# An eight-core decoder step: the opening in a new order, and another chain behind attention

## The chip, the cores and the metric

One Trainium2 chip; the kernel runs on 8 of its cores. The metric is the device time of the slowest core, in microseconds (us). A core has five engines with an instruction queue each: TensorE (PE; its weight loads are listed as PEld), VectorE (DVE), ScalarE (ACT), GpSimd (POOL) and SyncE (SP, which here only issues DMAs). Sixteen DMA engines per core carry the transfers.

## The reference

Batch 8, 256 tokens, width 128. Two decoder layers of three residual blocks each; ahead of each block the activations are layer-normed.

```
x += minGRU(norm(x))                # gates k = W x + b; log-space scan over tokens; Wd      (768 gate rows)
x += cross_attention(norm(x), ctx)  # 16 heads of width 8, + (-log(dist + 1e-9)) * |scale|, softmax over 256 keys
x += moe(norm(x))                   # 8 experts, top 2, capacity 641 pairs per expert, ranked over ALL 2048 tokens
x += gated_linear_attention(norm(x))# 16 heads, S_t = g_t S_(t-1) + k_t v_t
x += mlstm(norm(x), ctx)            # 4 heads of width 32, exp gates, a decay matrix per head
x += moe(norm(x))                   # 8 experts, top 2, no capacity
```

The capacity of the first MoE couples the batch rows: a token's pair is dropped when 641 pairs of earlier rows and tokens have gone to that expert.

## The kernel before, in words

**Work and slots.** Each core finishes one batch row, its own. For the ranks it needs every row's choice of experts, and computes the minGRU and the cross-attention of all 8 rows itself, its own row first. These are the 8 *slots*, 0 to 7. A slot's attention is 16 *units* (two heads by one tile of 128 queries): score products (L897), a DVE operation that adds the distance bias and takes the row maximum (L1378), exp on ACT (L693), transposes on PE (L916), copies of them by ACT and DVE (L680), and the weighing of the values (L938). Slot 0's result becomes x; of the others only routing logits are kept.

**Order.** Every engine's instructions are written out in one fixed order. Generators (`rnn`, `proj`, `attention`, `outcome`, `own_route`, `first_moe`) yield a place, counted in slots (`rnn_at`, `proj_at`, `unit_at`, `out_at`, `own_at`, `moe_at`), and `course` merges them by place; semaphores hold the engines together. The rnn and the projections of slot k+1 and later lie between the units of an earlier slot. What comes ahead of slot 0's first scores is called the *opening* here: norm (L1229), turn (L815), gates (L836), tanh (L649), scan, rnn output (L845), norm, keys (L859), values (L862), queries (L874), slots 0 and 1 side by side.

**The scores' operands.** q and k are cut in three bf16 parts each (`PARTS`), so that a product over 72 rows (9 pairs of parts by head width 8) gives fp32 scores. Rows have to change partitions for it, and go through DRAM in `bounce_qk`: q in five blocks and k in three are written (L453 to L455, 512 KB together), then read by six DMAs of 24 rows of 8 KB (L462) into `qr` and `kr`, 72 rows each, 1180 KB a slot. The cutting is copy, subtract, copy, subtract: all on DVE for slot 0 (L1326, L1333, L1336), subtractions on POOL for the others (L559, L562). SP issues loads and these in a fixed order too; each slot's write waits for the slot before to be read, and its read for the buffer's scores to be done.

**Fillers.** `keep_clock(n)` (L810) issues n products of a zero tile (two passes of 256 columns each) into a bank not used at the time; they compute nothing.

**Behind attention.** `combine`: with the last slot's choice (`sel_other`, L1444) PE counts ranks by products with a triangle (`earlier`) and with ones, in fp32, eight columns each (L1041 to L1053); DVE cuts the gates by the capacity (L1508) and adds five experts weighed by the gates (L1517), ACT weighs three more (L740) and POOL adds these up (L593), DVE adds both to x (L1521). `middle` is linear attention, where eight scans (L1554) carry the state with the decay `gT` from SBUF, and then the mLSTM: products of q and k (L1120, L1121), filler, the gates' row chain on DVE (L1573 to L1583), the decay matrices (L1136), weighing (L1141 to L1143). `tail` is its norm, and `second_moe` has ups L1170 and downs L1001.

## Time and profile before

| | us |
|---|---|
| median of 3 runs | 357.32 (357.12 to 358.37) |
| the profiled execution | 359.26 |
| span of its slowest core, core 7 | 357.2 |
| spans of the eight cores | 353.4 to 357.2 |
| busy on the page's core: PE, DVE, ACT, POOL | 315.8, 240.5, 241.7, 72.0 |

The span goes from a core's first instruction to its last; the execution's own time is some 2 us longer. Times below are on core 7, from its span's start. On core 7 slot 0's scores start at 44.17, slot 1's at 68.19, the last slot's bias operation ends at about 257, and the first MoE's combine ends at about 274.7.

### The profile page before, as it was taken

Reading aid. Unit: us, or ns where it says so; the run is one execution under the profiler, and the core shown is the slowest. Engines: PE = TensorE matmul, PEld = TensorE weight load, DVE = VectorE, ACT = ScalarE, POOL = GpSimd, SP = SyncE. Lnnn points to the kernel's source line nnn. Section 1 sums busy time; section 2 is a strip of 40 time slices with the busy share of each in tenths; the row PEclk is TensorE's granted clock in tenths of the full one; section 3 lists DMA queues with packets and bytes.
Section 4 is the critical chain, followed back from the end, with each engine's and each line's share of the span. In section 5 each row is a group of like instructions: output and inputs, shape, how many; then the busy total and the mean of one; then the engine's idle time right before and its main releaser. Section 6 shows DMA issues by size and latency. Waiting matters only on the chain.

```text
span 356.4 us, 8323 instructions; the slowest of 8 cores (353.4 to 357.2 us)
## 1 busy us (share of the span) xinstructions
PE 315.8 (89%) x2788; PEld 253.2 (71%) x2788; DVE 240.5 (67%) x973; ACT 241.7 (68%) x559; POOL 72.0 (20%) x96
## 2 busy tenths in 40 slices
PE   4864598999999999999999999999979887878996
PEld 3643475787677877877877877788758665657996
DVE  4266468869989969979969877766736684454212
ACT  1573059999999899899899899988932304305351
POOL 4141231241350250241241140000002220120000
PEclk9688559999999999999999999999976999559999
DMA  7702707916727425506106016840300000000000
GB/s 210 236 18 71 162 4 164 291 46 162 172 60 158 127 59 135 150 26 148 25 24 153 20 34 157 241 121 2 118 4 0 0 0 2 0 0 0 4 0 15
DMA packets 26114, 29.56 MB, mean 83 GB/s; under 512 B 2764, under 2 KB 21460, under 8 KB 24792
## 3 DMA queue, kind: packets, MB, share of 16 engines
q1 hardware_dynamic: 26072, 29.03, 31.7%
q8 instruction: 22, 0.36, 0.4%
q14 instruction: 20, 0.16, 0.2%
HBM read 24.70 MB, written 4.33 MB: 81 GB/s over the span
## 4 chain that ended last, share of the span: by engine, by line
PE 60%; DVE 16%; ACT 9%; issue 8%; DMA 4%; POOL 1%; SPq 1%; DVEq 0%; ACTq 0%; POOLq 0%
PE bank L916 12%; PE bank L1001 8%; PE bank L938 8%; PE bank L836 6%; PE bank L897 5%; ACT prob L693 4%; PE bank L1170 4%; PE bank L1020 3%; DMA kr<-bounce_k 2%; PE bank L845 2%; PE bank L815 2%; PE bank L810 2%; DVE mix L1274 2%; ACT pT L680 1%; DVE n_rnn_xn L1229 1%
## 5 line engine op out<-in xcount | busy, mean ns | idle before, releaser
L693 ACT ACTIVATE prob<-mix,mneg 128x256 f32<-128x256 f32 x256 | 120.4, 512 | 7.4 <-DVE mneg L1378 7.3
L1378 DVE CUSTOM_DVE_ANT_0 mix<-bank,nb 128x256 f32<-128x256 f32 x256 | 97.3, 419 | 21.3 <-PE bank L897 14.9
L916 PE MATMUL bank<-rnn_pack,prob 128*128 128x128 f32 x512 | 81.2, 281 | 0.1
L680 ACT COPY pT<-bank 128x512 f32<-128x512 f32 x112 | 65.1, 581 | 4.9 <-PE bank L916 4.4
L916 PEld LDWEIGHTS bank<-rnn_pack,prob 128*128 128x128 f32 x512 | 57.4, 142 | 14.8 <-issue 11.8
L897 PE MATMUL bank<-kr,qr 72*128 72x256 bf16 x256 | 50.1, 279 | 2.5 <-DMA kr<-bounce_k 2.3
L938 PE MATMUL bank<-pT,v_pad 128*32 128x128 f32 x1024 | 41.2, 278 | 3.1 <-ACT pT L680 3.0
L938 PEld LDWEIGHTS bank<-pT,v_pad 128*32 128x32 f32 x1024 | 24.3, 109 | 18.7 <-issue 10.6
L836 PE MATMUL bank<-n_rnn_xnT,rnn_pack 128*128 128x256 f32 x96 | 31.6, 440 | 1.8 <-ACT n_rnn_xnT L635 0.9
L897 PEld LDWEIGHTS bank<-kr,qr 72*128 72x128 bf16 x256 | 25.2, 101 | 9.6 <-DMA kr<-bounce_k 2.7
L1001 PE MATMUL bank<-w_down,hid 128*128 128x128 f32 x256 | 31.2, 276 | 0.0
L1001 PEld LDWEIGHTS bank<-w_down,hid 128*128 128x128 f32 x256 | 30.2, 192 | 0.7 <-issue 0.3
L810 PE MATMUL bank<-idle_zeros 128*128 128x256 f32 x78 | 24.3, 474 | 3.9 <-DVE mstat L1632 2.7
L649 ACT ACTIVATE mix<-bank,b_rnn_half 128x256 f32<-128x256 f32 x48 | 21.0, 477 | 8.6 <-PE bank L836 8.6
L810 PEld LDWEIGHTS bank<-idle_zeros 128*128 128x128 f32 x78 | 18.6, 247 | 7.6 <-DVE mstat L1632 2.8
L836 PEld LDWEIGHTS bank<-n_rnn_xnT,rnn_pack 128*128 128x128 f32 x96 | 18.4, 222 | 5.3 <-ACT mix L649 1.9
L1378 DVE DVE_READ_ACCUMULATOR2_ANT mneg<- 128x1 f32 x256 | 21.4, 84 | 0.0
L792 ACT ACTIVATE hid<-bank,later_pack 128x256 f32<-128x256 f32 x32 | 13.1, 475 | 11.9 <-PE bank L1170 11.7
L635 ACT COPY n_rnn_xnT<-bank 128x256 f32<-128x256 f32 x10 | 3.8, 380 | 22.2 <-PE bank L815 22.2
L1659 DVE SCALAR_TENSOR_TENSOR x_e<-bank,gate,x_e 128x128 f32<-128x128 f32 x16 | 4.9, 346 | 20.2 <-PE bank L1001 20.2
L559 POOL TENSOR_TENSOR mix<-mix,qk_p 128x512 f32<-128x512 f32 x7 | 8.1, 1160 | 48.0 <-DVE qk_p L1326 48.0
L845 PE MATMUL bank<-rnn_pack,mix 128*128 128x128 f32 x64 | 10.0, 303 | 8.2 <-DVE mix L1285 8.2
(251 smaller groups left out, 475.2 us busy)
## 6 DMA issues: line engine op xcount, KB each, us to landing
qr<-bounce_q SPq DMA_DIRECT2D x24, 192.0 KB
kr<-bounce_k SPq DMA_DIRECT2D x24, 192.0 KB
w_up<-in_w_up SPq DMA_DIRECT2D x8, 512.0 KB, 8.0
w_down<-in_w_down SPq DMA_DIRECT2D x8, 512.0 KB, 10.4
nb<-in_dist SPq DMA_DIRECT2D x8, 256.0 KB, 6.5
bounce_q<-qk_p SPq DMA_DIRECT2D x8, 192.0 KB, 2.6
bounce_k<-qk_p SPq DMA_DIRECT2D x8, 192.0 KB, 3.0
later_pack<-in_later_pack SPq DMA_DIRECT2D x1, 1028.5 KB
```

What stands on the lines that cost most here:

```text
L649: last = nc.scalar.activation(dst[:, e], gate_bank(k, g)[:, e * S:(e + 1) * S], ACT.Tanh, bias=b_rnn_half[:, g * EH + e:g * EH + e + 1], s ...
L680: nc.scalar.copy(pT[:, unit % PT_RING], bank[TURN + unit % 2][:]).then_inc(pT_act.sem, 1)
L693: last = nc.scalar.activation(prob[:, unit % PROB_RING, j], sc[:, unit % SC_RING, j], ACT.Exp, scale=-1.0, bias=mneg[:, k % 2, col:col + 1])
L810: nc.tensor.matmul(bank[idle][:, 0:S], idle_zeros[:, 0:P], idle_zeros[:], start=True, stop=True)
L836: last = nc.tensor.matmul(gate_bank(k, g)[:, half(e)], w_rnn[:, c * P:(c + 1) * P], n_rnn.xnT[:], start=True, stop=True)
L845: last = nc.tensor.matmul(bank[RNN][:, tok(n)], hT[:, e, tok(n)], wd_rnn[:, e], start=(e == 0), stop=(e == EH - 1))
L897: last = nc.tensor.matmul(bank[SCORE + unit % 2][:, half(j)], qr[:, k % 2, h, tok(qt)], kr[:, k % 2, h, :], start=True, stop=True)
L916: last = nc.tensor.transpose(bank[TURN + unit % 2][:, tok(NT * j + kt)], prob[:, unit % PROB_RING, j, tok(kt)], ident[:])
L938: last = nc.tensor.matmul(bank[VALUE][g * GROUP:(g + 1) * GROUP, to:to + P], window, pT[:, unit % PT_RING, tok(NT * j + kt)], start=first, ...
L1001: last = nc.tensor.matmul(to[:, tok(n)], hid[:, e % HID_RING, c, tok(n)], w_down[:, e, c], start=(c == 0), stop=(c == FC - 1))
L1170: last = nc.tensor.matmul(bank[2 * (e % 2) + c2][:, half(c)], w_up[:, e, f:f + P], n_moe.xnT[:], start=True, stop=True)
L1378: last = nc.vector.tensor_tensor_reduce(sc[:, unit % SC_RING, j], bank[SCORE + unit % 2][:, j * S:(j + 1) * S], nb[:, k, qt], 1.0, BIG, AL ...
```

## The change

It has four parts. (1) The opening is written out by hand in `opening()` of each engine: POOL's memsets first; k projected, cut, written and read ahead of q; q cut and written part by part and read in two halves of the heads; fillers 8, 4, 10 and 3 calls long in place of 5, 5 and 2; the loads in smaller packs and in another order; slot 1's rnn earlier in it (`SECOND_RNN`), slot 1's projections 0.24 slot later. (2) In every slot q has three blocks in DRAM and k five, and the six reads become two, by a pattern of three times 24 rows (`spread`). (3) Behind attention the ranks known by then are counted early, in bf16, with a filler; two bf16 products of 16 columns follow the last choice, behind a filler of 8 calls; the gates are cut by one DVE operation; PE adds ACT's three experts, by products with the identity. (4) The decay of linear attention lies in PSUM (`decay_l`), with other key banks and one wait; the filler ahead of the mLSTM's decay matrices has 10 calls for 5, and the tail's have 5 and 9 for 7. The core of the diff:

```diff
-RNN_AHEAD = (0.65, 0.10, -0.01)
-PROJ_AHEAD = (-0.05, -0.01, -0.08)
+RNN_AHEAD = (None, None, -0.01)
+PROJ_AHEAD = (None, -0.25, -0.08)
...
+OPENING_US, SLOT_US = 29.0, 27.0
+
+SECOND_RNN = {0.05: 7.6, 0.08: 7.7, 0.11: 7.8, 0.19: 10.5, 0.22: 9.7, 0.25: 11.3, 0.27: 11.8, 0.285: 12.2, 0.3: 8.9,
+              0.36: 17.0, 0.375: 17.4, 0.42: 12.7, 0.435: 13.1, 0.45: 17.9, 0.465: 18.3, 0.55: 15.4, 0.565: 15.8,
+              0.6: 19.2, 0.615: 19.6, 0.75: 22.2, 0.76: 22.7, 0.61: 23.2, 0.01: 23.9, 0.5: 24.6, 0.8: 25.7, 0.89: 26.9,
+              0.99: 17.95, 0.97: 18.9}
...
+        def open_at(us):
+            return (us - OPENING_US) / SLOT_US
...
-        KEY_BANKS, QUERY_BANKS = (3, 4, 0, 1), (5, 6, 2, 5)
...
+        KEY_BANKS, QUERY_BANKS = (3, 4, 3, 1), (5, 6, 2, 5)
...
+            def spread(bounce, shift, h0=0, h1=H):
+
+                return bass.AP(bounce.tensor, h0 * S, [[shift * P * S, PARTS], [H * S, PARTS * HD], [1, (h1 - h0) * S]])
+
+            def k_to_dram(arrived):
+                sp.dma_start(bounce_k[0:PARTS].rearrange("a p t -> p a t"), qk_p[:, 1]).then_inc(arrived, 16)
+                sp.dma_start(bounce_k[PARTS:].rearrange("a p t -> p a t"), qk_p[:, 1, 0:PARTS - 1]).then_inc(arrived, 16)
...
+                sp.wait_ge(parts_ready.sem, k)
+                if k == 1:
+                    sp.wait_ge(first_qr[0], 32)
+                    sp.wait_ge(first_qr[1], 16)
+                else:
+                    sp.wait_ge(qr_in.sem, qr_in.at(k - 2, qr_in.per))
+                sp.dma_start(bounce_q.rearrange("a p t -> p a t"), qk_p[:, 0]).then_inc(bounced.sem, 16)
+                k_to_dram(bounced.sem)
+                sp.wait_ge(bounced.sem, bounced.at(k - 1, 48))
                 if k >= 2:
                     sp.wait_ge(s_psum.sem, s_psum.at(k - 2, UNITS))
-                for s in range(PARTS):
-                    block_rows = slice(s * PARTS * HD, (s + 1) * PARTS * HD)
-                    for dst, src in ((qr, bounce_q[s:s + PARTS]), (kr, bounce_k)):
-                        sp.dma_start(dst[block_rows, k % 2], src.rearrange("a (d h) t -> (a d) h t", h=H)).then_inc(qr_in.sem, 16)
+                sp.dma_start(qr[:, k % 2], spread(bounce_q, 0)).then_inc(qr_in.sem, 16)
+                sp.dma_start(kr[:, k % 2], spread(bounce_k, 1)).then_inc(qr_in.sem, 16)
...
             load_x(0)
             setup_load(sp, rnn_pack[:], a["rnn_pack"], rnn_weights_in)
             load_x(1)
-            for k in range(SLOTS):
-                sp.dma_start(nb[:, k], a["dist"][k]).then_inc(dist_loaded.sem, 16)
+            setup_load(sp, row_pack[:], a["row_pack"], row_in)
             load_ctx(0)
+            setup_load(sp, wd_rnn[:], a["wd_rnn"], rnn_out_in)
+            load_dist(0)
             setup_load(sp, att_pack[:], a["att_pack"], weights_in)
+            load_dist(1)
             load_ctx(1)
+
+            sp.wait_ge(k_cut, PARTS)
+            k_to_dram(k_out)
+            load_ctx(2)
+            sp.wait_ge(k_out, 32)
+            sp.dma_start(kr[:, 0], spread(bounce_k, 1)).then_inc(first_qr[0], 16)
+            for part in range(PARTS):
+                sp.wait_ge(q_cut, part + 1)
+                sp.dma_start(bounce_q[part], qk_p[:, 0, part]).then_inc(q_out, 16)
             load_x(2)
-            load_ctx(2)
-            bounce_qk(0)
+            sp.wait_ge(q_out, 16 * PARTS)
+            for i in range(2):
+                heads = (i * H // 2, (i + 1) * H // 2)
+                sp.dma_start(qr[:, 0, heads[0]:heads[1]], spread(bounce_q, 0, *heads)).then_inc(first_qr[i], 16)
...
+            def opening():
+                yield open_at(0)
+                set_buffers()
+                yield open_at(4.8)
+                pool.wait_ge(consts_set, CONSTS)
+                inverse_root(0, 0)
...
-                for e in range(1, ACT_EXPERTS):
-                    pool.wait_ge(expert_weighed.sem, e + 1)
-                    if e >= 2:
-                        pool.wait_ge(weighed_sum.sem, e - 1)
-                    nc.gpsimd.tensor_tensor(y_exp[:, 0], y_exp[:, 0], y_exp[:, e], ALU.add).then_inc(weighed_sum.sem, 1)
...
-            keep_clock(5, VALUE)
+            keep_clock(8, VALUE)
...
+            def opening():
+                yield open_at(6.4)
+                turn(0, bank[RNN], 0)
+                yield open_at(7.3)
+                pe.wait_ge(xnT_ready[0].sem, 1)
+                for g in range(3):
+                    if g == 2:
+                        pe.wait_ge(rnn_prepared, 2)
+                    for e in range(EH):
+                        gate_product(0, g, e)
+                yield open_at(10.0)
+                pe.wait_ge(row_in, 16 * ROW_LOADS)
+                keys(0)
+                values(0)
+                yield open_at(14.0)
+                pe.wait_ge(rnn_out_in, 16 * OUT_LOADS)
+                pe.wait_ge(rnn_prepared, PREPARED)
+                rnn_output(0)
+                yield open_at(15.9)
+                pe.wait_ge(weights_in, 16 * LOADS)
+                nc.tensor.matmul(bank[ROUTE][:, 0:NE], center[:], w_route[:, 0], start=True, stop=True).then_inc(fold_psum, 1)
+                keep_clock(4, VALUE)
+                yield open_at(18.4)
+                pe.wait_ge(v_ready.sem, 1)
+                turn(1, bank[PROJ], 0)
+                yield open_at(19.3)
+                pe.wait_ge(xnT_ready[1].sem, 1)
+                nc.tensor.matmul(bank[PROJ][:, S:2 * S], w_x[:, 0], n_att.xnT[:], start=True, stop=True).then_inc(q_psum.sem, 1)
...
+                nc.tensor.matmul(bank[ROUTE][:, 2 * NE:3 * NE], bo_rep[:], wrc[:], start=True, stop=True).then_inc(fold_psum, 1)
+                keep_clock(10, VALUE)
+                yield open_at(24.9)
...
+                yield open_at(27.5)
+                keep_clock(3, VALUE)
...
+            def known_ranks():
...
+                nc.tensor.matmul(ranks(0, 1), counting[:, 0], sel_own[:, 0], start=True, stop=False, skip_group_check=True)
+                for n in range(1, NT):
+                    nc.tensor.matmul(ranks(n, n + 1), counting[:, 0], sel_own[:, n], start=False, stop=False, skip_group_check=True)
+                    for m in range(n):
+                        nc.tensor.matmul(ranks(n, n + 1), counting[:, 1], sel_own[:, m], start=False, stop=False, skip_group_check=True)
+                pe.wait_ge(choice_added.sem, SLOTS - 2)
+                for m in range(NT):
+                    nc.tensor.matmul(ranks(0, NT), counting[:, 1], every(chosen[:, m]), start=False, stop=False, skip_group_check=True)
+                keep_clock(1)
...
-                for n in range(NT):
-                    for m in range(NT):
-                        nc.tensor.matmul(ranks(n), ones[:], chosen[:, m], start=False, stop=False, skip_group_check=True)
+                keep_clock(8)
...
                 pe.wait_ge(choice_made.sem, SLOTS - 1)
-                for n in range(NT):
-                    for m in range(NT):
-                        last = nc.tensor.matmul(ranks(n), ones[:], sel_other[:, m], start=False, stop=m == NT - 1, skip_group_check=True)
+                for m in range(NT):
+                    last = nc.tensor.matmul(ranks(0, NT), counting[:, 1], every(sel_other[:, m]), start=False, stop=m == NT - 1,
+                                            skip_group_check=True)
                 last.then_inc(rank_psum.sem, 1)
+                pe.wait_ge(expert_weighed.sem, 1)
+                keep_clock(1)
+                for e in range(ACT_EXPERTS):
+                    pe.wait_ge(expert_weighed.sem, e + 1)
+                    last = nc.tensor.matmul(bank[PROJ][:, 0:S], ident[:], y_exp[:, e].rearrange("p n d -> p (n d)"),
+                                            start=e == 0, stop=e == ACT_EXPERTS - 1)
+                last.then_inc(weighed_sum.sem, 1)
...
+                    if i == 2:
+                        pe.wait_ge(kv_ready.sem, 1)
...
-                keep_clock(5)
+                keep_clock(10)
...
+                keep_clock(5)
                 pe.wait_ge(hvar_ready.sem, 1)
-                keep_clock(7)
+                keep_clock(9)
...
+                yield open_at(13.9)
+                dve.wait_ge(qk_sb.sem, 1)
+                nc.vector.tensor_copy(qk_p[:, 1, 0], qk_f[:, 1]).then_inc(k_cut, 1)
+                dve.wait_ge(buffers_set, BUFFERS)
+                nc.vector.tensor_tensor(v_pad[:, 0, :, 1:, 0:HD], bank[PROJ][:, S:2 * S].rearrange("p (n h d) -> p n h d", n=NT, h=H),
+                                        bv_row[:].rearrange("p (h d) -> p h d", h=H).unsqueeze(1).to_broadcast([P, NT, H, HD]),
...
+                nc.vector.tensor_tensor(x, tiles(bank[RNN][:, 0:S]), x, ALU.add).then_inc(x_rnn.sem, 1)
+                dve.wait_ge(x_rnn.sem, 1)
+                layer_norm(1, x, 0)
+                yield open_at(16.6)
+                dve.wait_ge(k_cut, 1)
+                link(nc.vector.tensor_tensor(qk_f[:, 1], qk_f[:, 1], qk_p[:, 1, 0], ALU.subtract))
+                nc.vector.tensor_copy(qk_p[:, 1, 1], qk_f[:, 1]).then_inc(k_cut, 1)
+                yield open_at(17.6)
+                normalised(1, x, 0)
+                dve.wait_ge(k_cut, 2)
+                nc.vector.tensor_tensor(qk_p[:, 1, 2], qk_f[:, 1], qk_p[:, 1, 1], ALU.subtract).then_inc(k_cut, 1)
...
+                yield open_at(20.4)
+                dve.wait_ge(qk_sb.sem, 2)
+                nc.vector.tensor_copy(qk_p[:, 0, 0], qk_f[:, 0]).then_inc(q_cut, 1)
+                dve.wait_ge(q_cut, 1)
+                link(nc.vector.tensor_tensor(qk_f[:, 0], qk_f[:, 0], qk_p[:, 0, 0], ALU.subtract))
+                nc.vector.tensor_copy(qk_p[:, 0, 1], qk_f[:, 0]).then_inc(q_cut, 1)
+                dve.wait_ge(q_cut, 2)
+                nc.vector.tensor_tensor(qk_p[:, 0, 2], qk_f[:, 0], qk_p[:, 0, 1], ALU.subtract).then_inc(q_cut, 1)
...
-                ranks = bank[ROUTE][:, S:S + NT * NE].rearrange("p (n e) -> p n e", n=NT)
-                link(nc.vector.tensor_scalar(cnt[:], ranks, CAPACITY - 0.5, 0.5, ALU.is_lt, ALU.mult))
-                nc.vector.tensor_tensor(gate[:], gate[:], cnt[:], ALU.mult).then_inc(gates_cut.sem, 1)
+                ranks = bank[RNN][:, 0:NT * NE].rearrange("p (n e) -> p n e", n=NT)
+                nc.vector.scalar_tensor_tensor(gate[:], ranks, CAPACITY - 0.5, gate[:], ALU.is_lt, ALU.mult).then_inc(gates_cut.sem, 1)
...
-                dve.wait_ge(weighed_sum.sem, ACT_EXPERTS - 1)
-                link(nc.vector.tensor_tensor(x_mid[:], x_e0[:], y_exp[:, 0], ALU.add))
+                dve.wait_ge(weighed_sum.sem, 1)
+                link(nc.vector.tensor_tensor(x_mid[:], tiles(bank[PROJ][:, 0:S]), x_e0[:], ALU.add))
...
-                link(nc.vector.tensor_scalar(gT, gT, 0.5, 0.5, ALU.mult, ALU.add))
+                link(nc.vector.tensor_scalar(decay_l, gT, 0.5, 0.5, ALU.mult, ALU.add))
...
-                        last = nc.vector.tensor_tensor_scan(st[:, i % 2, r], gT, kv[:, i % 2, r], 0.0, ALU.mult, ALU.add)
+                        last = nc.vector.tensor_tensor_scan(st[:, i % 2, r], decay_l, kv[:, i % 2, r], 0.0, ALU.mult, ALU.add)
```

## Rows read from the trace of the kernel before

**Rows 1.** Windows by stage: stretch, length, busy PE, PEld, DVE, ACT, POOL, PEclk, DMA share, GB/s.

```profile
0.00:44.00 44.00, 25.71 (x96) 19.34 (x96) 20.84 (x66) 17.09 (x32) 12.54 (x26) 0.82 0.52 141
...
44.20:69.50 25.30, 23.41 (x202) 17.88 (x202) 19.81 (x91) 20.43 (x50) 7.11 (x8) 0.85 0.55 139
...
123.30:150.60 27.30, 27.05 (x295) 21.62 (x294) 23.78 (x104) 25.48 (x61) 7.32 (x9) 1.00 0.47 112
...
257.50:263.60 6.10, 4.35 (x65) 3.09 (x66) 0.31 (x2) 3.62 (x8) 0.22 (x1) 1.00 0.15 41
...
263.60:274.00 10.40, 9.40 (x37) 8.52 (x37) 6.82 (x22) 1.86 (x6) 1.74 (x2) 0.51 0.01 2
...
304.60:314.10 9.50, 8.99 (x34) 7.13 (x32) 2.67 (x7) 2.81 (x9) 1.64 (x4) 0.50 0.00 0
```

**Rows 2.** Timeline, opening: start, length, engine, line, operation, count, idle before, its releaser.

```profile
1.26 3.88 PE L810 MATMUL bank<-idle_zeros 128*128 128x256 f32 x10 [1.26 <-POOL phalf L513]
...
5.64 2.69 DVE L1229 TENSOR_SCALAR n_rnn_xn<-x_in,n_rnn_mv,n_rnn_rstd 128x128 f32<-128x128 f32 x2 [0.88 <-POOL n_rnn_rstd L526]
...
9.60 5.25 PE L836 MATMUL bank<-n_rnn_xnT,rnn_pack 128*128 128x256 f32 x12 [0.46 <-ACT n_rnn_xnT L635]
...
14.89 0.84 ACT L649 ACTIVATE mix<-bank,b_rnn_half 128x256 f32<-128x256 f32 x2 [0.63 <-PE bank L836]
...
18.90 1.13 PE L845 MATMUL bank<-rnn_pack,mix 128*128 128x128 f32 x8 [1.89 <-DVE mix L1285]
```

**Rows 3.** Timeline, from the cut operands to the first scores.

```profile
29.94 0.69 DVE L1336 TENSOR_TENSOR qk_p<-mix,qk_p 128x512 bf16<-128x512 f32 x1
...
34.62 0.38 SPq L462 DMA_DIRECT2D qr<-bounce_q  x1
...
44.17 1.04 PE L897 MATMUL bank<-kr,qr 72*128 72x256 bf16 x4 [2.64 <-DMA kr<-bounce_k]
...
51.28 1.15 POOL L562 TENSOR_TENSOR qk_p<-mix,qk_p 128x512 bf16<-128x512 f32 x1 [1.47 <-DVE qk_p L1333]
```

**Rows 4.** Timeline of PE, round the end of slot 0.

```profile
66.58 0.61 PE L862 MATMUL bank<-att_pack,ctxT_f 128*128 128x128 f32 x4
...
68.19 0.38 PE L897 MATMUL bank<-kr,qr 72*128 72x256 bf16 x2
```

**Rows 5.** Windows (columns as in Rows 1): 24-row reads alone, then the loads.

```profile
83.00:90.00 7.00, 6.64 (x88) 5.12 (x87) 6.68 (x29) 6.47 (x17) 0.00 (x0) 1.00 0.76 175
...
2.50:17.80 15.30, 10.71 (x32) 7.92 (x31) 6.03 (x15) 4.93 (x10) 4.51 (x9) 0.78 0.85 251
```

**Rows 6.** Timeline behind attention.

```profile
267.44 0.23 DVE L1444 TENSOR_SCALAR sel_other<-cnt,att_pack 128x16 f32<-128x16 f32 x1
...
268.29 1.85 PE L1053 MATMUL bank<-sel_other,later_pack 128*128 128x8 f32 x8
...
270.61 3.65 DVE L1517 SCALAR_TENSOR_TENSOR x_e<-y_exp,gate,x_e 128x128 f32<-128x128 f32 x10
...
274.29 0.43 DVE L1521 TENSOR_TENSOR x_mid<-x_e,y_exp 128x256 f32<-128x256 f32 x1
```

**Rows 7.** DVE lines: shortest, median and longest in ns, first and last start.

```profile
L1554 DVE TENSOR_TENSOR_SCAN mix<-mix x8: 659/673/1746, 282.5 to 291.0; 128x256 f32<-128x256 f32 x8
...
L1378 DVE CUSTOM_DVE_ANT_0 mix<-bank,nb x256: 360/420/429, 45.0 to 256.6; 128x256 f32<-128x256 f32 x128
...
L1229 DVE TENSOR_SCALAR n_rnn_xn<-x_in,n_rnn_mv,n_rnn_rstd x16: 340/345/2629, 5.6 to 177.5; 128x128 f32<-128x128 f32 x16
```

**Rows 8.** Groups of instructions, DVE, 264 to 293: busy us, mean ns, idle before.

```profile
L1554 DVE TENSOR_TENSOR_SCAN mix<-mix 128x256 f32<-128x256 f32 x8 | 6.8, 889 | 0.4 <-POOL mix L604 0.4
```

**Rows 9.** Timeline, mLSTM.

```profile
299.51 2.43 PE L810 MATMUL bank<-idle_zeros 128*128 128x256 f32 x10
...
304.12 0.41 DVE L1583 TENSOR_TENSOR u<-mix 4x256 f32<-4x256 f32 x1
...
313.41 0.62 PE L1143 MATMUL bank<-ctx_tok,mix 128*128 128x33 f32 x2
```

More of the change, by code:

```diff
@@ L413, in head_at, with course @@
             return 0.70 + 0.05 * h
-        def course(rnn, proj, attention, outcome, own_route, first_moe, combine, middle, tail, second_moe):
+        def course(opening, rnn, proj, attention, outcome, own_route, first_moe, combine, middle, tail, second_moe, known_ranks=tuple):
             slots = range(SLOTS)
-            side_by_side(*[rnn(k) for k in slots], *[proj(k) for k in slots], attention(),
-                         *[outcome(k) for k in slots], own_route(), first_moe())
+            side_by_side(opening(), *[rnn(k) for k in slots[1:]], *[proj(k) for k in slots[1:]], attention(),
+                         *[outcome(k) for k in slots], own_route(), first_moe(), iter(known_ranks()))
             combine()
@@ L623, in second_moe @@
                 inverse_root(5, 0)
-            course(rnn, proj, attention, outcome, own_route, first_moe, combine, middle, tail, second_moe)
+            course(opening, rnn, proj, attention, outcome, own_route, first_moe, combine, middle, tail, second_moe)
         @block.scalar
@@ L794, in second_moe @@
                         last.then_inc(hid_ready[1].sem, 1)
-            course(rnn, proj, attention, outcome, own_route, first_moe, combine, middle, tail, second_moe)
+            course(opening, rnn, proj, attention, outcome, own_route, first_moe, combine, middle, tail, second_moe)
         @block.tensor
@@ L866, in proj @@
+            def proj(k):
+                yield proj_at(k, 0.05)
+                pe.wait_ge(qk_sb.sem, qk_sb.at(k - 1, 2))
+                if k >= 2:
+                    pe.wait_ge(lx_ready.sem, k - 1)
+                keys(k)
+                yield proj_at(k, 0.07)
+                values(k)
                 yield proj_at(k, 0.21)
@@ L1189, in second_moe @@
                         up(e + 2)
-            course(rnn, proj, attention, outcome, own_route, first_moe, combine, middle, tail, second_moe)
+            course(opening, rnn, proj, attention, outcome, own_route, first_moe, combine, middle, tail, second_moe, known_ranks)
         @block.vector
@@ new lines, in proj @@
+                for n in range(NT):
+                    last = nc.vector.scalar_tensor_tensor(logit_x[:, k, n], bank[PROJ][:, n * NE:(n + 1) * NE], n_att.std[:, n:n + 1],
+                                                          bowr[:], ALU.mult, ALU.add)
+                last.then_inc(lx_ready.sem, 1)
+                if k == 1:
+                    dve.wait_ge(k_out, 32)
+                    dve.wait_ge(q_out, 16 * PARTS)
+                else:
+                    dve.wait_ge(bounced.sem, bounced.at(k - 2, 48))
@@ L1662, in second_moe @@
                     dve.wait_ge(expert_added.sem, e + 1)
-            course(rnn, proj, attention, outcome, own_route, first_moe, combine, middle, tail, second_moe)
+            course(opening, rnn, proj, attention, outcome, own_route, first_moe, combine, middle, tail, second_moe)
 def _layout(inp):
```

413 lines of the change are left out of this document (230 added, 183 removed).

## The prediction

> **What bounds the kernel now.** I read the windows by stage first [rows 1]. In a middle slot PE is busy 27.05 of 27.30 us at full clock: there only less PE work or a faster PE helps, and the change gives slots 1 to 7 neither. In the opening, 44 us, PE is busy 25.71 and DMA half the time; no engine bounds it, a chain does. It shows in the timeline: x normalised at 8.33, gates 9.60, last tanh end 15.73, rnn output 18.90 [rows 2]; cut operands at 30.63, first read issued at 34.62, first scores at 44.17, released by the k read [rows 3]. Behind attention PE runs at half clock twice, from 263.6 to 274.0 and from 304.6 on (PEclk 0.51, 0.50) [rows 1], in stretches where it, not its supplier, is busy (8.99 of 9.50 us).
>
> **Opening, to the rnn's output.** Two normalisations take 2.69 us beside POOL's memsets, where the line's median of one is 0.345 [rows 2, 7]; with the memsets first it is 0.69, so the gates start at 9.60 − 2.0 = 7.6. The fillers in front, 16 passes, fit before: ten took 3.88 us from 1.26, partly at half clock [rows 2], and six more at the full-clock 0.243 of ten in 2.43 [rows 9] end at 6.6. The gates' twelve products took 5.25 at half clock; at full they take 12 × 0.243 = 2.9, and the last two tanh follow 0.88 behind (15.73 against 14.85): tanh end 7.6 + 2.9 + 0.9 = 11.4. If the clock stays at half, 13.7. From tanh to rnn output 3.17 as before (18.90 − 15.73), hence 14.5. Keys and values of slot 0, now behind the gates on PE, fall into the wait for the scan.
>
> **Opening, to the scores.** Output to cut operands took 30.63 − 18.90 = 11.73. Taken away from between are slot 1's norm and half the cutting (k's is done earlier, 0.75 of 1.5), POOL's addition and the crossing with it, products at half clock; I put these at 3.8, bounded by 1.5 (only the cuts and the clock) and 4.5. Then q is cut at 14.5 + 7.9 = 22.4, and k at about 18.6: its first cut waits for nothing, its last stands behind slot 0's second norm, which needs the rnn's output and is over some 4 us after its start. Written as before in 34.62 − 30.63 = 4.0, k is read from 22.6: 590 KB (half the slot's 1180) at the 175 GB/s of the 24-row reads [rows 5] take 3.4, and 1.5 for issue and landing: 27.5. q's writes go behind it and end near 27.5 too; its first half, 295 KB, takes 1.7 + 1.5. Scores at 30.6, 13.6 us earlier. The bounds: 27.6 if q's writes run beside the read of k, 33 to 35.7 with the clock low and q behind everything.
>
> **Slot 0.** From scores to scores it is 68.19 − 44.17 = 24.0 [rows 3, 4], with the clock low in its first part (PEclk 0.85 over the stretch [rows 1]). That goes: PE busy 23.41 × 0.85 = 19.9 at full clock. Against it slot 1's keys and values come in, about 1.2 (values 0.61 [rows 4], keys likewise), and slot 1's projections stand 0.24 × 24.6 = 5.9 us later. Their parts were ready at 52.43 (51.28 + 1.15 [rows 3]), the slot could use them 13.5 later at 65.97, 2.2 ahead of slot 1's scores; 5.9 later, with the read's six issues now two (1.1 to 1.8 saved), they are up to 1.5 to 2 late. Their chain being less crowded I take 0.5 of it, and keep 24.0 to 24.6: of 13.6, 13.0 reach slot 1. Slots 1 to 7 stay at 27.3; their parts are ready 8 to 9 us into a slot and must only land in 27.
>
> **The two reads.** Bytes and 8 KB rows are the same, so I price them as before. The 24-row reads ran at share 0.76, that is 12 of the 16 engines, 14.6 GB/s each [rows 5]. The Trainium skill (DMA: Bandwidth & Descriptors, "Why a DMA increments its semaphore by 16 and not by 1") takes the largest number up to 16 that divides the slowest dimension of both patterns; for 24 rows that is 12, and the trace agrees. 
>
> **What I price at nothing.** *Loads.* The gates were released by ACT's copy, not by weights [rows 2], so the smaller first pack gains nothing; keys and `w_x` wait for a pack that is third in SP's queue, and the loads, at 251 GB/s [rows 5], have brought 2 MB by 10 us. The distances' second half lands later; only the logs wait for it. *ACT.* Behind k's evacuation four logs and two table loads are queued ahead of slot 0's second copy; they run from 12 to 15.5, the copy is due at 18. If a distance comes late, everything there slips with it, a microsecond or so. *SP.* Slot 0's k write now stands behind all loads but x and ctx of slots 2 and 3, as before. *PE.* The early counts and one filler, about 1 us, fall into the 1.75 us that PE idles between 257.5 and 263.6 [rows 1]. The new wait for `kv` ahead of the third key product holds up what is queued behind it on PE, the query products; DVE is done with that bank before: 0, at most 0.3 each way.
>
> **Combine.** The last choice ends at 267.67, yet the ranks end at 270.14, since L1053's eight fp32 passes wait for the eight of L1049 and run at half clock, 1.85 us; the gates are used from 270.61 [rows 6]. After: two bf16 products of 16 columns and one DVE operation, some 0.6 us as L1444's 0.23 twice and a hand-over, 268.3. That is −2.3. POOL's additions cease; L1517's ten took 3.65 [rows 6], where an operation of the same size in L1229 takes 0.345 alone [rows 7]: −0.2. PE's three additions of 256 columns run while these ten do and would cost 3 × 0.24 = 0.7 if they came after. The filler of 8 calls is 16 passes: 3.9 us at full clock, from 263.8 done at 267.7, and no delay; at half it would end at 271 and cost 1.4 in place of the gain.
>
> **Scans.** L1554's eight take 6.8 us [rows 8], with a median of 673 and a longest of 1746 ns [rows 7], beside POOL's products L604. At the median they take 5.4. Reading the decay from PSUM: L1378, which reads PSUM and SBUF, keeps 360 to 429 in all 256 [rows 7]. −1.5, bounded by 0 and −1.7; the write of the decay to PSUM costs 0.1, hidden.
> The Trainium skill (SBUF — State Buffer, "Who interferes with whom") says that a DVE operation with two SBUF inputs contends with one of GpSimd that reads SBUF and that one with a single SBUF input doesn't; by it the gain would be 1.6.
>
> **mLSTM.** Ten more passes follow the ten of 299.51 and end near 304.4, before u is ready at 304.53 (304.12 + 0.41) [rows 9]: free. They fill the idle PE after which the clock fell; at full clock the 8.99 us of PE work from 304.6 to 314.1 [rows 1] would be 4.5, but exp and the chain between take a share (ACT 2.81): weigh_m ends not at 314.03 (313.41 + 0.62) [rows 9] but 310.9, −3.1, bounded by 0 (clock falls all the same) and −4.2. The tail's longer filler −0.2.
>
> **Sum.** 13.0 + 2.5 + 1.5 + 3.1 + 0.2 = 20.3 from the profiled execution's 359.26: 339.0. The runs' median is 357.32, 1.94 below that execution: 337.0.
>
> **The rivals.**
> *Slot 1's operands late.* The 0.24 slot aren't covered: slot 1 starts 5.9 − 2.2 + some contention, up to 6 us, later than said: 343. For it: only 2.2 us of slack, and k and q are written in one go behind slot 0's second read. Against: the read of slot 0 is over earlier.
> *The clock falls all the same.* Fillers at half clock in combine (+1.4 for −2.3), mLSTM gains nothing (3.1), gates at half (2.3 less, partly caught): 344. For it: between 257.5 and 263.6 PE is busy 4.35 of 6.10, and the clock fell thereafter [rows 1]. Against: the fillers stand just in those gaps.
> *More than said.* Scores at 28, and slot 0 shorter by 1 to 2 with the clock full: 333.
> *The two reads on 3 engines* (slower). 1180 KB over three are 393 KB each; an engine moved 14.6 GB/s [rows 5] and at most 251 / 16 / 0.85 = 18.5 in the loads: 21 to 27 us a slot where 9.5 are taken now. Parts ready at 8.3 into a slot (52.43 − 44.17), writing 4.0, reading 21, landing 1.5: a slot of 35 against 27.3, seven times 7.7 = 54, and 10 in the opening: about 405. It decides from the point where parts, write and read exceed the slot: above 14 us of reading. For it: the skill's rule, borne out at 12. Against: the 72 rows of the destination.
>
> **How the numbers follow.** Forecast 337 (331 to 343 of its own) 0.50; late operands 343, 0.15; clock 344, 0.13; more 333, 0.12; three engines 405, 0.10. Faster by over 0.5% (1.8 us, about what a measurement can tell from no change) in all but the last, less 0.02 for accidents: 0.88, 0.02, 0.10. The range 331 to 346 leaves out the 0.10 and the edges of the others.
>
> **What would show it.** Right: first scores at 30 to 31 and PEclk near 1 from 7 us on; slot 1's scores 24 to 25 later with no wait on `qr`; DMA share 0.75 in the reads; ranks used at 268.3; scans all under 0.8; PEclk 1.0 from 304 to 314. Wrong: a share of 0.19 in the reads, PE waiting for `qr` or `kr` in every slot, the fillers of combine ending after the choice.

## The result: slower, 415 us against 358

The changed kernel takes 415.44 us (median of 4 runs, 411.93 to 418.44), the kernel before beside it 357.76 (357.12 to 358.37): 1.158 times as long, 95% interval 1.150 to 1.166. The forecast was 337. The fourth rival, two reads on 3 of the 16 DMA engines (405, chance 0.10), is what happened. In some executions, of the kernel before too (one of 11 timed beside f1 below took 385.99), the cores of one die show a lower granted clock and the time is longer; medians here are of all executions, ratios and intervals leave those out.

### The profile after

The page, and PE's waits in the attention of core 7 (engine, tile and line, what it waited for: us, times, longest):

```profile
span 410.2 us, 8425 instructions; the slowest of 8 cores (400.5 to 410.2 us)
...
PE 347.5 (85%) x2849; PEld 280.3 (68%) x2849; DVE 236.5 (58%) x978; ACT 248.3 (61%) x562; POOL 69.4 (17%) x94
...
DMA 41%; PE 40%; DVE 5%; SPq 3%; POOL 3%; issue 3%; ACT 3%; DVEq 0%; POOLq 0%; ACTq 0%
...
PEld bank L1026 <- DMA kr<-bounce_k: 32.7, 7, 9.2
PE bank L1026 <- DMA kr<-bounce_k: 31.0, 7, 9.0
```

The chain that ended last now consists of DMA for 41%, and PE waits for `kr` in each of the slots 1 to 7, 31 us together. In the kernel before it waited for `kr` once, 2.64 us [rows 3].

Windows of core 7 (columns as in [rows 1]): slot 0 whole, and two stretches in which little but a slot's read is under way:

```profile
44.60:86.00 41.40, 29.06 (x215) 22.45 (x216) 21.29 (x98) 22.35 (x53) 8.50 (x10) 0.71 0.32 91
...
211.00:225.00 14.00, 13.32 (x147) 10.69 (x145) 13.65 (x59) 12.77 (x30) 2.10 (x3) 1.00 0.20 83
239.00:253.00 14.00, 13.58 (x150) 10.95 (x147) 12.55 (x53) 12.76 (x31) 1.40 (x2) 1.00 0.19 80
```

A share of 0.19 to 0.20 is 3 of 16 engines (0.1875) and a little beside them; the 24-row reads had 0.76 [rows 5]. (The window of [rows 5] also holds the start of the experts' loads, issued from 85.49 on. In the opening of the kernel before, where hardly anything else moves, the share is 0.76 as well:)

```profile
37.00:40.00 3.00, 1.93 (x9) 1.56 (x8) 1.96 (x10) 0.47 (x1) 0.71 (x2) 0.77 0.76 167
```

The prediction had named 0.19 as the mark of this rival. Slots 0 to 6, from one slot's first bias operation to the next one's, take 40.0, 37.3, 37.1, 34.3, 32.1, 29.1 and 31.5 us where they took 24.6 to 27.3. The Trainium skill's rule on the number of engines (DMA: Bandwidth & Descriptors, "Why a DMA increments its semaphore by 16 and not by 1") gives 3 for a pattern led by a count of three, and the trace agrees.

The opening in the timeline (core 7):

```profile
1.26 6.73 PE L899 MATMUL bank<-idle_zeros 128*128 128x256 f32 x16 [1.26 <-POOL phalf L568]
...
8.67 2.86 PE L913 MATMUL bank<-n_rnn_xnT,rnn_pack 128*128 128x256 f32 x12 [0.46 <-ACT n_rnn_xnT L699]
...
15.57 1.32 PE L922 MATMUL bank<-wd_rnn,mix 128*128 128x128 f32 x8
...
25.51 0.86 SPq L526 DMA_DIRECT2D kr<-bounce_k  x1
...
36.88 1.46 SPq L534 DMA_DIRECT2D qr<-bounce_q  x2
...
44.60 1.04 PE L1026 MATMUL bank<-kr,qr 72*128 72x256 bf16 x4 [3.52 <-DMA qr<-bounce_q]
```

The rnn's output comes 3.3 us earlier than before (15.57 against 18.90 [rows 2]), and nothing of it is left at this core's first scores (44.60 against 44.17 [rows 3]; 42.7 against 43.5 on the mean of the cores): k's read goes from 25.51 to about 36, q's third write, queued behind it on the same engines, lands at 36.87, and only then q's reads start.

Behind attention, where no such read is under way, the rest of the change can be read by itself (core 7):

```profile
322.77 3.70 PE L899 MATMUL bank<-idle_zeros 128*128 128x256 f32 x16
...
326.05 0.23 DVE L1626 TENSOR_SCALAR sel_other<-cnt,att_pack 128x16 bf16<-128x16 f32 x1
326.35 0.21 PE L1186 MATMUL bank<-sel_other,counting 128*128 128x16 bf16 x2
...
326.80 2.71 DVE L1700 SCALAR_TENSOR_TENSOR x_e<-y_exp,gate,x_e 128x128 f32<-128x128 f32 x10
...
329.38 4.05 PE L899 MATMUL bank<-idle_zeros 128*128 128x256 f32 x18
329.65 0.42 DVE L1704 TENSOR_TENSOR x_mid<-bank,x_e 128x256 f32<-128x256 f32 x1
...
333.27 0.38 PE L904 MATMUL bank<-rnn_pack,n_rnn_xn 128*128 128x128 f32 x2
...
338.53 1.27 DVE L1737 TENSOR_TENSOR_SCAN mix<-bank,mix 128x256 f32<-128x256 f32 x2
```

From the last choice (its end at 326.28; 267.67 before) to x it is 3.79 us, where it was 7.05 (274.72 − 267.67 [rows 6]; 6.78 on the mean of the cores). The filler of 18 passes now starts behind the additions and ends at 333.43, later than the norm; the turn behind it comes 0.6 us late.

### The profile page after: what moved, and what is told of

The parts are those of the page before. It is cut to its first block, busy times and chain, and to the rows that moved or that the text cites. A ratio compares the mean times of both kernels' runs of the same rounds, so it can differ in the third digit from the quotient of the medians.

```text
span 410.2 us, 8425 instructions; the slowest of 8 cores (400.5 to 410.2 us)
## 1 busy us (share of the span) xinstructions
PE 347.5 (85%) x2849; PEld 280.3 (68%) x2849; DVE 236.5 (58%) x978; ACT 248.3 (61%) x562; POOL 69.4 (17%) x94
## 4 chain that ended last, share of the span: by engine, by line
DMA 41%; PE 40%; DVE 5%; SPq 3%; POOL 3%; issue 3%; ACT 3%; DVEq 0%; POOLq 0%; ACTq 0%
DMA kr<-bounce_k 32%; PE bank L899 7%; PE bank L1045 6%; DMA bounce_k<-qk_p 5%; PE bank L1130 5%; PE bank L1314 3%; PE bank L1026 3%; PE bank L913 3%; PE bank L1067 3%; DMA bounce_q<-qk_p 2%; POOL qk_p L630 2%; DMA qr<-bounce_q 2%; PE bank L904 1%; PE bank L1149 1%; PE bank L1010 1%
## 5 line engine op out<-in xcount | busy, mean ns | idle before, releaser
L782 ACT ACTIVATE prob<-mix,mneg 128x256 f32<-128x256 f32 x256 | 120.0, 508 | 24.5 <-DVE mneg L1560 24.4
L1045 PE MATMUL bank<-rnn_pack,prob 128*128 128x128 f32 x512 | 90.0, 304 | 0.1
L1026 PE MATMUL bank<-kr,qr 72*128 72x256 bf16 x256 | 54.6, 300 | 34.6 <-DMA kr<-bounce_k 31.0
L1045 PEld LDWEIGHTS bank<-rnn_pack,prob 128*128 128x128 f32 x512 | 64.3, 154 | 17.4 <-issue 11.9
L1067 PE MATMUL bank<-pT,v_pad 128*32 128x128 f32 x1024 | 46.1, 303 | 2.1 <-ACT pT L769 1.9
L899 PE MATMUL bank<-idle_zeros 128*128 128x256 f32 x148 | 42.8, 451 | 2.3 <-POOL phalf L568 1.3
L1067 PEld LDWEIGHTS bank<-pT,v_pad 128*32 128x32 f32 x1024 | 26.8, 117 | 20.6 <-issue 14.0
L899 PEld LDWEIGHTS bank<-idle_zeros 128*128 128x128 f32 x148 | 33.1, 230 | 8.1 <-POOL phalf L568 1.3
L1130 PE MATMUL bank<-w_down,hid 128*128 128x128 f32 x256 | 31.5, 277 | 0.0
L922 PE MATMUL bank<-wd_rnn,mix 128*128 128x128 f32 x64 | 11.5, 335 | 14.1 <-DVE mix L1501 14.1
L922 PEld LDWEIGHTS bank<-wd_rnn,mix 128*128 128x128 f32 x64 | 9.9, 237 | 15.6 <-issue 15.4
L1543 DVE COPY pT<-bank 128x512 f32<-128x512 f32 x16 | 11.1, 691 | 11.7 <-PE bank L1045 11.6
```

What stands on the lines that cost most here:

```text
L782: last = nc.scalar.activation(prob[:, unit % PROB_RING, j], sc[:, unit % SC_RING, j], ACT.Exp, scale=-1.0, bias=mneg[:, k % 2, col:col + 1])
L899: nc.tensor.matmul(bank[idle][:, 0:S], idle_zeros[:, 0:P], idle_zeros[:], start=True, stop=True)
L922: last = nc.tensor.matmul(bank[RNN][:, tok(n)], hT[:, e, tok(n)], wd_rnn[:, e], start=(e == 0), stop=(e == EH - 1))
L1026: last = nc.tensor.matmul(bank[SCORE + unit % 2][:, half(j)], qr[:, k % 2, h, tok(qt)], kr[:, k % 2, h, :], start=True, stop=True)
L1045: last = nc.tensor.transpose(bank[TURN + unit % 2][:, tok(NT * j + kt)], prob[:, unit % PROB_RING, j, tok(kt)], ident[:])
L1067: last = nc.tensor.matmul(bank[VALUE][g * GROUP:(g + 1) * GROUP, to:to + P], window, pT[:, unit % PT_RING, tok(NT * j + kt)], start=first, ...
```

## The experiments

All were timed beside the kernel before, whose medians there were 358.4 to 359.3.

### Three kernels on the form of the reads

**e1_24rows**: the changed kernel with 24-row reads, in the opening too. The core of the edit:

```diff
-                sp.dma_start(qr[:, k % 2], spread(bounce_q, 0)).then_inc(qr_in.sem, 16)
-                sp.dma_start(kr[:, k % 2], spread(bounce_k, 1)).then_inc(qr_in.sem, 16)
+                for s in range(PARTS):
+                    sp.dma_start(qr[block_of(s), k % 2], rows_of(bounce_q[0:PARTS])).then_inc(qr_in.sem, 16)
+                    sp.dma_start(kr[block_of(s), k % 2], rows_of(bounce_k[s:s + PARTS])).then_inc(qr_in.sem, 16)
```

> The changed kernel with its reads again in pieces of 24 rows (six a slot, for slot 0 three for k and three for each half of q); all else as changed. Theory A, the two large reads sit on 3 of 16 DMA engines because their DRAM pattern is led by a count of 3: a slot's read falls from about 20 us to 6 to 9, PE no longer waits for kr, slots take 27.3, the time is 337 (333 to 343), 78 us under the changed kernel. Theory B, the new opening and the late projections of slot 1 are slow in themselves: over 360, with PE still waiting for qr or kr.

**e2_row_outer**: still two DMAs, the same bytes, two dimensions of the pattern exchanged.

```diff
-                return bass.AP(bounce.tensor, h0 * S, [[shift * P * S, PARTS], [H * S, PARTS * HD], [1, (h1 - h0) * S]])
+                return bass.AP(bounce.tensor, h0 * S, [[H * S, PARTS * HD], [shift * P * S, PARTS], [1, (h1 - h0) * S]])
```

> The changed kernel, still one DMA for q and one for k, but the pattern in DRAM is led by the 24 rows with the three copies inside (the 72 rows of qr and kr come in another order, the same for both, so the products are the same). Theory A (the leading count picks the engines): 12 engines, DMA share 0.75 in the reads, the time within 1% of the kernel with 24-row reads, about 337. Theory C, what is slow is one DMA that reads the same DRAM rows three times, by a step of zero or overlapping blocks: as slow as the changed kernel, 405 to 418.

**e3_before_spread**: the kernel before with the changed form of reads alone.

```diff
-                        sp.dma_start(dst[block_rows, k % 2], src.rearrange("a (d h) t -> (a d) h t", h=H)).then_inc(qr_in.sem, 16)
+                sp.dma_start(qr[:, k % 2], spread(bounce_q, 1)).then_inc(qr_in.sem, 16)
+                sp.dma_start(kr[:, k % 2], spread(bounce_k, 0)).then_inc(qr_in.sem, 16)
```

> The kernel before with only its six reads a slot replaced by two whose DRAM pattern is led by a count of 3. Theory A: each read of 1180 KB takes about 21 us in place of 9.5, so the first scores come some 11 us later and slots take 32 to 38: 405 to 435. Theory B (the new opening is the slow part): within 2% of 357.

Measured: e1 361.37 (360.60 to 361.73), e2 363.79 (361.82 to 388.43 in 12 executions, three of them over 372), e3 427.01 us. Windows inside a slot's read, with the experts' loads beside it, of e1 (core 3) and of e2 (core 0); then one inside the first read of e3, and PE's wait for `kr` in it (core 7):

```profile
79.00:83.50 4.50, 4.18 (x55) 3.24 (x57) 4.33 (x21) 3.97 (x11) 0.00 (x0) 1.00 0.88 183
```

```profile
80.00:84.50 4.50, 4.18 (x49) 3.23 (x48) 4.31 (x20) 3.98 (x10) 0.00 (x0) 1.00 0.88 218
```

```profile
44.00:50.00 6.00, 0.00 (x0) 0.00 (x0) 0.00 (x0) 0.00 (x0) 0.00 (x0) 0.50 0.19 80
...
PE bank L898 <- DMA kr<-bounce_k: 51.1, 8, 12.9
```

e1 and e2 have left the share of 0.19 far behind, and on the cores of both kernels that run at full clock slots 1 to 5 are 26.7 to 27.3 again and slot 6 is 24.5 (24.8 before). The order of two dimensions is the whole difference between the changed kernel and e2, so theory A holds for the reads and C falls: that one DMA reads the same rows three times isn't what costs. In e3 the form alone brings the share of 0.19 to the kernel before and makes it 68.5 us slower, which falsifies B as the cause of the 58 us. But 337 was not reached either; e1 stood at 361, and its cores fall in two groups:

```profile
core 0: 359.9 us, clock 0.895
core 1: 359.1 us, clock 0.895
core 2: 345.6 us, clock 0.969
core 3: 344.6 us, clock 0.970
...
core 6: 359.2 us, clock 0.895
core 7: 357.0 us, clock 0.902
```

The windows of 60 to 170 us, core 0 and then core 3 of e1, show the difference: PE is as busy, at a granted clock of 0.81, and has done 1037 products instead of 1164.

```profile
60.00:170.00 110.00, 109.98 (x1037) 87.65 (x1036) 85.73 (x389) 93.32 (x217) 29.54 (x34) 0.81 0.48 115
...
60.00:170.00 110.00, 107.28 (x1164) 85.17 (x1163) 97.77 (x444) 103.28 (x246) 31.79 (x38) 1.00 0.50 123
```

That grant, between TensorE's 2.4 and 1.2 GHz, begins on core 0 at 12.7 us and ends at 172.8, with spells of 0.50 between, as on the other cores, up to 61; 146 us of it are at 0.81. The profile of the kernel before shows it on no core, that of the changed kernel on all eight, for 109 to 119 us.

### Six kernels on the grant of 0.81

All but the last two have 24-row reads.

**f1_start3**: `keep_clock(8, VALUE)` ahead of the opening becomes `keep_clock(3, VALUE)`.

> The changed kernel with 24-row reads and the first filler of the opening cut from 8 calls to 3; the other fillers as changed. With 8 calls a part of the cores shows a granted clock of 0.81 from 12.7 to 172.8 us and ends at 359, the others 1.00 and end at 345. Theory D (the lower grant follows PE working at full clock without a pause through the first 12 us): PE now idles from 3.5 to 6.8 ahead of the gates, the clock falls to 0.50 there as in the kernel before, no core shows 0.81, all cores end at 345 to 348: 347 to 350. Theory E (it comes from other work of the new opening, or from chance on the chip): 0.81 on a part of the cores still, time 361.

**f2_few_fillers**: the opening's four fillers 3, 0, 2, 0 for 8, 4, 10, 3.

> The changed kernel with 24-row reads and nearly no fillers in the opening: 3, 0, 2 and 0 calls for 8, 4, 10 and 3. Theory D: no core shows 0.81; the gates and the first scores run at half clock, first scores 2 to 3 us later than with fillers, 348 to 353. Theory E: 0.81 on a part of the cores, 361 or more.

**h5_start5**: the first filler 5.

> The changed kernel with 24-row reads and a first filler of 5 calls, between the 8 of the change (0.81 granted on a part of the cores in every execution, 361) and 3 (never, 349.5). Theory D (the lower grant follows the amount of PE work at full clock in the first 12 us): a mixture, 0.81 on few cores or none, 348 to 361, but fewer cores than with 8. Theory E (chance, tied to the hour of the run and not to the filler): as likely with 5 as with 3 or 8.

**o1_start8_only**: 8, 0, 2, 0.

> The changed kernel with 24-row reads and the first filler of 8 calls as changed, but the later fillers of the opening 0, 2 and 0 calls for 4, 10 and 3. With the first filler at 3 or 5 calls no core showed 0.81 from 13 to 173 us, with all four fillers as changed a part of the cores did in every execution. Theory F (the first filler alone decides): 0.81 from 13 us on a part of the cores again, about 361. Theory G (the sum of the opening's fillers decides, or chance): none, 349 to 351.

**g1_before_start15**: the kernel before with 15 calls for 5 in front.

> The kernel before with its first filler lengthened from 5 to 15 calls, so that PE has no pause from 1.3 us to the end of the gates; nothing else. Theory D: a part of the cores, two or more at a time, show 0.81 from about 12 to 172 us and end some 14 us later: 365 to 373. Theory E: no 0.81, the clock full at the gates, 355 to 358.

**i1_after_start3**: the changed kernel, its reads included, with 3 in front.

> The changed kernel as it stands, its two reads on 3 engines included, with the first filler cut from 8 calls to 3. If the granted clock of 0.81 that all its cores showed from 13 to 173 us comes with the filler, it is gone here on all. The time then tells what it cost beside slow reads: PE waits for kr in each slot, so I expect little, 403 to 413 against 415. If the clock had been the main cost: under 380.

| kernel | opening's fillers | median us | cores with 0.81 from 13 us in the profile |
|---|---|---|---|
| e1 | 8, 4, 10, 3 | 361.37 | 0, 1, 6, 7 |
| e2 (two reads led by the rows) | 8, 4, 10, 3 | 363.79 | 2 to 7 |
| o1 | 8, 0, 2, 0 | 361.21 | all eight |
| h5 | 5, 4, 10, 3 | 351.11 | none |
| f1 | 3, 4, 10, 3 | 349.51 | none |
| f2 | 3, 0, 2, 0 | 349.48 | none |
| g1 | 15, 5, 2 in the kernel before | 357.82 | none |
| i1 | 3, 4, 10, 3, reads on 3 engines | 417.41 | none |

On the new opening the first filler decides (theory F): with 8 calls all 20 executions of e1, e2 and o1 took 360.6 us or more, with 3 or 5 none of the nine of f1, f2 and h5 took over 351.4, and f1 is 0.974 of the kernel before (0.971 to 0.977).

Theory D as I had put it falls: in f1 six of eight cores kept the full clock through the opening's first 12 us and did not get 0.81, and g1's profile, with PE at work in front of the gates without a pause, shows none either. The profile is one execution of nine, though. Seven took 357.1 to 358.0; one took 370.96, with cores 6 and 7 at a mean clock of 0.87 and some 14 us longer than in those, which is the size that theory D had named, and one 385.23, with one die at 0.80 to 0.85; the kernel before itself took 385.99 once in 11, with one die at 0.81 to 0.82. So the old opening isn't free of such a clock; what the runs show is that 8 calls brought it in 20 of 20 executions of the new one. Why 8 calls tip the new opening nearly always and 15 the old one seldom or never stays open.

f2 against f1 also says that the later fillers of the opening bring nothing: the first scores are at 34.2 and 34.3 us (means over eight cores), and not 2 to 3 us apart as I had expected. And i1 says what the grant cost the changed kernel: nothing that can be told (417.41 against 415.44, where 403 to 413 was expected), because PE waited for reads.

### Three kernels on the rest

**k1_order**: f1 with three moves.

```diff
             load_ctx(2)
+            load_x(2)
             sp.wait_ge(k_out, 32)
...
-                keep_clock(9)
+                keep_clock(6)
...
+                keep_clock(2, 3)
                 for h in range(MH):
                     yield head_at(h)
                     weigh_m(h)
```

> The changed kernel with 24-row reads, first filler 3, and three small moves that act in different stretches. (1) x of slot 2 is loaded ahead of the wait for k's write: if slot 1's scan in the opening was held up on DVE by the statistics of slot 2, the first scores come 0.5 to 1.5 earlier. (2) The filler behind the PE additions has 6 calls for 9: if it delayed the turn of the next norm, 0.6 less from the combine to the first scan. (3) A filler of 2 calls between the mLSTM's decay matrices and its weighing, in an unused bank: if the clock falls at 295 because PE idles there, it stays full to the end of the weighing, 2.5 us less; if it falls anyway, 0. Together 345 to 349.

350.73 us (349.42 to 351.20), outside the 345 to 349 and no difference from f1 that can be told. Move 2 did what it should: from x to the first scan it is 7.93 us on all eight cores (8.46 in f1, 7.80 before). Move 3 did nothing that can be told: over the weighing the clock is 0.51 in f1 and 0.53 in k1 (means of the cores), and it takes 5.33 us in both on core 7. Move 1 shows what holds the first scores. In f1 (core 7) DVE waits for x of slot 2, whose load stands behind q's writes in SP's queue; its statistics stand ahead of slot 1's scan, and slot 1's rnn output ahead of the first scores on PE:

```profile
27.65 0.49 DVE L1392 BATCH_NORM_STATS2 n_rnn_stats<-x_in 128x6 f32<-128x128 f32 x2 [4.21 <-DMA x_in<-in_x]
28.06 1.26 DVE L1510 TENSOR_TENSOR_SCAN mix<-mix 128x256 f32<-128x256 f32 x2
...
29.46 2.04 PE L931 MATMUL bank<-wd_rnn,mix 128*128 128x128 f32 x8 [4.65 <-DVE mix L1510]
...
31.30 1.06 PE L1035 MATMUL bank<-kr,qr 72*128 72x256 bf16 x4
```

With the load moved, that output comes at 28.1 instead of 32.4 (means of the cores), and the scores wait for DMA instead (core 7 of k1):

```profile
33.55 1.04 PE L1035 MATMUL bank<-kr,qr 72*128 72x256 bf16 x4 [4.34 <-DMA qr<-bounce_q]
```

So two chains end there nearly together: the scores came only 0.3 us forward (34.3 to 34.0), the first bias operation 1.2 (36.1 to 34.8), and slot 0, counted by the bias operations, became 1.4 longer.

**m1_pool_order**: k1, POOL's scaling for slot 1 at place 0.90 instead of 0.63, and no last filler.

> As the kernel with the three moves, and two more in slot 0: POOL's scaling of slot 1's bias stands behind its two gate operations of slot 2's rnn, and the opening's last filler (3 calls, at half clock behind the first scores) is gone. If PE's 3.1 us wait in slot 0 comes from POOL's queue (cuts 43.9 to 46.8, scaling 46.7 to 48.3, gates 48.3 to 49.5), slot 0 takes 26 to 27.5 instead of 28.6, and the time falls by 1.2 to 2.6. If slot 1's operands set slot 0's length, it stays at 28.6.

351.38 us (348.03 to 352.35), no difference that can be told. Slot 0 is 28.1 on the mean where it was 30.0 in k1 (28.6 in f1); the first bias operation lies 1.3 later and slot 1 is 0.7 longer, which cancels it. PE's wait for that scan fell from 3.1 to 1.9 us on every core, so POOL's queue is a part of slot 0's length. In its place PE now waits 0.6 to 3.5 us for slot 1's `kr` (0 to 2.7 in k1): the late operands stand right behind, and the repair brings nothing by itself. In f1 it stands so (timeline, core 7): the cuts of slot 1, then the scaling, then the two gate operations of slot 2's rnn, for which DVE and through it PE wait, PE 3.1 us.

```profile
43.89 1.17 POOL L636 TENSOR_TENSOR mix<-mix,qk_p 128x512 f32<-128x512 f32 x1 [8.48 <-DVE qk_p L1542]
45.60 1.16 POOL L639 TENSOR_TENSOR qk_p<-mix,qk_p 128x512 bf16<-128x512 f32 x1 [0.55 <-DVE qk_p L1545]
...
46.74 1.57 POOL L642 TENSOR_SCALAR nb<-nb,dscale_abs 128x512 f32<-128x512 f32 x1
...
48.28 0.62 POOL L623 TENSOR_SCALAR mix<-mix 128x512 f32<-128x512 f32 x1
...
51.75 1.19 PE L931 MATMUL bank<-wd_rnn,mix 128*128 128x128 f32 x8 [3.07 <-DVE mix L1510]
```

**n1_row_outer_start3**: the two exchanged dimensions of e2, the first filler 3, and 6 calls for 9 behind the additions.

> The changed kernel with two DMAs for q and k whose DRAM pattern is led by the 24 rows, first filler 3, and 6 calls for 9 behind the PE additions: the smallest repair. If the leading count was all that was wrong with the two reads, it equals the kernel with 24-row reads (349.5) less 0.5 for the filler: 348 to 351, faster than before by 2.1 to 2.9%. If two large reads are worse than six in some other way (a later start for the second, more contention with the experts' loads): 352 to 358.

349.87 us (349.67 to 350.50), 0.9765 of the kernel before (0.9750 to 0.9779): faster than both kernels, and no different from the version with six reads. In its attention from 60 to 256 us (core 7) PE waits for `kr` once:

```profile
PE bank L1026 <- DMA kr<-bounce_k: 0.4, 1, 0.4
```

Two large reads are as good as six once they are led by the rows. Three short edits turn the 16% loss into a gain of 2.3%.

## Why the prediction was wrong

**The reads: the step that failed.** The paragraph on the two reads had the right row (0.76, 12 engines), the rule and its consequence, and then leaned on the destination's 72 rows because "each row is one packet of 8 KB whichever way it is grouped". That was an argument from the size of packets to the number of engines, with no row behind it; and by the rule as the paragraph itself puts it, both patterns count, so that 72 on one side can't lift the 3 on the other. The trace of before had shown nothing against the rule, and the patterns stood in the diff. What the runs showed in its place: a share of 0.19 wherever a count of three leads (the changed kernel, e3), and 58 and 68.5 us lost by it. The rival's mechanism, share and place came as worked out. Its price (whose terms, 337 + 54 + 10, add up to 401 and not 405) was close for another mix: a slot's 1180 KB took about 14 us where the read was alone (83 GB/s), against the 21 to 27 priced; from issue to scores it was 20 to 21 where the experts' loads run beside it (slots 1 to 4 and 7), and 17 to 18 where none do (5 and 6). So slots took 40 at first and 29 to 34 late, instead of 35 throughout; 405 against 415. That the two came so near is luck in part.

**What the other steps were worth** is seen in f1, with 24-row reads and 3 calls in front (means over eight cores, kernel before and f1; the first two by the bias operations):

| term | forecast | measured |
|---|---|---|
| first scores | −13.6 | −8.2 (44.3 to 36.1) |
| slot 0 | +0.6 | +4.3 (24.3 to 28.6) |
| behind the last bias | −7.3 | −5.3 (99.2 to 93.9) |

*First scores.* By the scores themselves it is −9.2 (43.5 to 34.3). The part up to the rnn's output came within some 1 us in the changed kernel (core 7): gates at full clock from 8.67 where 7.6 was said, output at 15.57 where 14.5 was. The first filler took 6.73 us for its sixteen passes, 0.42 each, and ended at 7.99 where I had 6.6, and the turn ahead of the gates stands behind it on PE. What was missed lies behind it, in two chains. Slot 1's scan waits in DVE's queue behind the statistics of slot 2, whose x is loaded late; in f1 that, and not q, holds the scores on seven of eight cores (the eighth waits 0.2 for q too). And q is written by 30.3 in f1 on the mean, where I had 27.5, with its halves read by six DMAs, so that the scores could hardly have come sooner (k1).

*Slot 0.* A term of 0.6 measured 4.3. What I had left out is a queue that the move passes: on POOL the late cuts stand ahead of slot 2's gate operations, and PE waits 3.1 us for it on every core of f1. PE's own work in the slot, said to shrink to 19.9 and grow by 1.2, grew from 22.4 to 24.9 (means): the clock isn't full but 0.86 to 0.89 over the slot (0.83 to 0.86 before), low at first behind PE's wait, and the opening's last filler runs behind the first scores then (2.77 us, core 7). The first rival (343) named late operands. In f1 PE waits for slot 1's `kr` 0 to 0.7 us, so that wasn't its wait; its 6 us came near by another road, and late operands bind more only once the queue is mended (m1). Its sum has a slip too: 5.9 − 2.2 less 1.1 to 1.8 is 1.9 to 2.6, not 1.5 to 2.

*Combine.* −3.0 measured (6.78 to 3.78; −3.27 on core 7) for −2.5: the ten operations of DVE took 2.71 instead of 3.65 where POOL no longer adds beside them. But +0.65 came behind it, the old filler pushed behind the additions, which I had not followed. The filler ahead of the ranks ends 0.2 us behind the last choice (326.47 against 326.28 in the changed kernel), which the prediction had named as a sign of being wrong; it costs nearly nothing.

*Scans.* −1.83 for −1.5 (11.15 to 9.32 from the first scan to the addition to x). With the decay in PSUM they take 662 to 690 ns each, next to POOL's products, where one had taken 1746 [rows 7] (changed kernel, core 7). No run changes the decay alone:

```profile
L1737 DVE TENSOR_TENSOR_SCAN mix<-bank,mix x8: 662/670/690, 338.5 to 345.2; 128x256 f32<-128x256 f32 x8
```

By the Trainium skill (SBUF — State Buffer, "Who interferes with whom") this is what one SBUF input in place of two should give; the trace agrees.

*mLSTM.* −0.68 for −3.1, the largest miss behind attention. The clock stays full over the decay matrices, but falls before the weighing, which takes 5.33 us as before (core 7 of f1; in the changed kernel's core 7 it is 5.20). The bound of 0 ("clock falls all the same") was near the case, and k1's filler didn't change it.

*The clock.* The second rival had the fillers too weak. The first one was too strong: an effect that no row of before shows, and worth 12 us to a kernel without the slow reads (e1 against f1). So even with the reads priced right the kernel as changed would have taken 361, not 337.

## What to carry to other kernels

When fewer and larger DMAs replace several, read the count of the leading dimension on both sides first: 24 rows on the outside and three copies within made this kernel some 67 us faster than three copies on the outside (349.87 against i1's 417.41, of which a shorter filler is 0.5). When a rule has been borne out by a row and a change breaks its condition, price by the rule, and let the reason against it show a row of its own. When an instruction is moved later, look on each in-order queue at who stands behind it; the load of x of slot 2 behind q's writes, and POOL's cuts ahead of a gate operation, each held PE for 3 us or more.
